# Expert results written to DRAM rows and fetched per token, and an earlier start of the graph layer's inputs

**Profiler page.** One profiled execution on the slowest core, in us unless ns is written; L12 is line 12 of the kernel. 1 busy time (PEld: TensorE's weight loads), 2 busy tenths in 40 slices (PEclk: granted clock), 3 DMA queues, 4 the chain that ended last, 5 costly groups with the idle time before them and its releaser, 6 DMA issues.

```text
span 505.2 us, 6346 instructions
## 1 busy us (share of the span) xinstructions
PE 459.5 (91%) x2294; PEld 365.9 (72%) x2294; DVE 409.2 (81%) x691; ACT 281.7 (56%) x303; POOL 78.7 (16%) x96
## 2 busy tenths in 40 slices
PE   4989779999999998996999989886799999999894
PEld 2745648888888787675899978565488888887773
DVE  8989883888989874865999787875779999977782
ACT  3164444777777664522444355445287787858742
POOL 5421000000000000237676100200000000000000
PEclk9999978999999999997999999979599999999998
DMA  8912643888887737786567144053659888863801
GB/s 289 289 56 60 232 141 149 305 318 306 311 329 284 276 124 320 233 296 190 164 200 255 60 166 167 0 190 122 227 207 341 317 317 328 313 262 136 317 8 43
DMA packets 23348, 109.21 MB, mean 216 GB/s; under 512 B 6204, under 2 KB 6876, under 8 KB 12432
## 3 DMA queue, kind: packets, MB, share of 16 engines
q1 hardware_dynamic: 18112, 93.86, 51.2%
q0 software_dynamic: 4912, 14.84, 9.2%
q10 hardware_dynamic: 288, 0.03, 0.1%
HBM read 106.43 MB, written 2.29 MB: 215 GB/s over the span
## 4 chain that ended last, share of the span: by engine, by line
PE 70%; DVE 16%; DMA 5%; ACT 4%; issue 2%; POOL 1%; DVEq 0%; ACTq 0%; SPq 0%; POOLq 0%
PE bank L1400 14%; PE bank L1401 13%; PE bank L1405 13%; PE bank L1779 3%; PE bank L1781 3%; DVE wlo L851 3%; PE bank L1395 3%; PE bank L1656 2%; PE bank L1393 2%; PE bank L1394 2%; PE bank L1596 2%; DMA node_rows<-A_sb 2%; PE bank L1530 1%; PE bank L1605 1%; DMA raw<-in_weights_dram 1%
## 5 line engine op out<-in xcount | busy, mean ns | idle before, releaser
L851 DVE TENSOR_TENSOR wlo<-raw,whi 128x2048 fp32r<-128x2048 f32 x73 | 165.4, 2287 | 17.6 <-ACT whi L611 16.3
L611 ACT ACTIVATE whi<-raw 128x2048 fp32r<-128x2048 f32 x73 | 137.3, 1911 | 8.2 <-PE bank L1748 8.2
L1400 PE MATMUL bank<-whi,xe_hi 128*128 128x512 f32 x192 | 79.3, 413 | 1.4 <-ACT xe_hi L640 1.4
L1401 PE MATMUL bank<-wlo,xe_hi 128*128 128x512 f32 x192 | 77.4, 403 | 0.0
L1405 PE MATMUL bank<-whi,xe_lo 128*128 128x512 f32 x192 | 52.7, 396 | 0.0
L1400 PE MATMUL bank<-whi,hT_hi 128*128 128x512 f32 (+1 forms) x124 | 46.8, 384 | 1.4 <-ACT hT_hi L663 1.4
L1401 PE MATMUL bank<-wlo,hT_hi 128*128 128x512 f32 (+1 forms) x124 | 45.5, 373 | 0.0
L1400 PEld LDWEIGHTS bank<-whi,xe_hi 128*128 128x128 f32 x192 | 37.3, 194 | 9.9 <-ACT xe_hi L640 1.8
L1401 PEld LDWEIGHTS bank<-wlo,xe_hi 128*128 128x128 f32 x192 | 37.4, 195 | 7.9
L1405 PEld LDWEIGHTS bank<-whi,xe_lo 128*128 128x128 f32 x192 | 36.7, 191 | 8.8
L591 POOL DMA_INDIRECT gath<-node_rows,src_i x34 | 38.8, 1140 | 23.5 <-DVE mp L1318 9.7
(11 more groups left out here) (293 smaller groups left out, 888.9 us busy)
## 6 DMA issues: line engine op xcount, KB each, us to landing
raw<-in_weights_dram SPq DMA_DIRECT2D x85, 1024.0 KB, 5.7
ea<-in_ea_dram SPq DMA_DIRECT2D x8, 256.0 KB
node_rows<-xn POOLq DMA_DIRECT2D x4, 256.0 KB, 2.5
gath<-node_rows,src_i POOLq DMA_INDIRECT x34
x<-in_x_dram SPq DMA_DIRECT2D x1, 512.0 KB, 3.9
gw<-in_L_ffn_gw_dram SPq DMA_DIRECT2D x1, 512.0 KB, 9.2
node_rows<-A_sb POOLq DMA_DIRECT2D x2, 256.0 KB, 7.8
out_dram<-x SPq DMA_DIRECT2D x2, 256.0 KB, 2.7
```

The lines of the kernel that those rows point to most:

```text
L611: act.activation(whi[n % SPL][:, :, :], raw[n % RAW][:, :, :], ACT.Copy).then_inc(hi_cut, 1)
L851: dve.tensor_tensor(wlo[n % SPL][:, :, :], raw[n % RAW][:, :, :], whi[n % SPL][:, :, :].bitcast(f32), ALU.subtract).then_inc(lo_cut, 1)
L1400: pe.matmul(ps, xh[:, blocks + k, :], whi[w % SPL][:, k, cs], start=first and k == 0, stop=False)
L1401: pe.matmul(ps, xh[:, blocks + k, :], wlo[w % SPL][:, k, cs], start=False, stop=False)
```

**Old kernel.**

| what | value |
|---|---|
| median of three runs | 510.08 us |
| profiled execution: time, span | 507.03 us, 505.2 us |
| TensorE (PE) busy | 459.5 us (91%) |
| VectorE (DVE) busy | 409.2 us (81%) |
| ScalarE (ACT) busy | 281.7 us (56%) |
| GpSimd (POOL) busy | 78.7 us (16%) |
| HBM traffic over the span | 215 GB/s |
| chain that ended last, by engine | PE 70%, DVE 16%, DMA 5%, ACT 4% |
| granted TensorE clock, mean | 0.96 |

**Reference program.**

```python
x = x + gnn_diffusion(layernorm(x))          # layer 1: dense 256x256 adjacency, three steps
# layer 2: 8 experts, H = 1024
combine[token, top_idx] = softmax(top_2(softmax(logits)))
out = sum_e combine[:, e] * (gelu(xf @ we1[e] + be1[e]) @ we2[e] + be2[e])
x = x + out
# layer 3: messages over 4352 edges
m   = relu(concat(h[src], edge_attr) @ W1.T + b1) @ W2.T + b2
agg = segment_sum(m, dst)                    # so b2 is weighted by each node's in-degree
x = x + batchnorm(gru(agg, h))
# layer 4: 8 experts, H = 512
y = sum_k rw[:, k] * (lstm_gates(x @ Wi[e_k] + b[e_k]) @ Wo[e_k] + bo[e_k])
x = x + y
```

**Patch.**

- An expert's whole result (unscaled, 128x512) is copied once from PSUM to `y_sb` and stored by GpSimd as 128 rows of a DRAM tensor `y_rows`. After the eighth, four indirect gathers fetch each token's first and second row; VectorE adds them to x with the token's weights (`token_sums`). Only further jobs still use `weighted_sum`. Tokens beyond the slots read a row of zeros.
- `turn_g` for experts 0 and 1, the `GT` of the first eight experts and their slot weights fall away; `turner` shrinks from 24 to 8 columns. The work for token weights, further jobs and `comb` moves from ahead of the loop to steps 1 to 3.
- The output biases are split in three parts and multiplied once in f32r (contraction of 24) at the end of the loop, where they were f32 (contraction of 8) at step 0.
- All bias rows go to DRAM in the kernel's first stage; the GpSimd work on them at the start of layer 3 falls away. The LSTM's bias rows are loaded after the edge gathers.
- The first chunk of layer 3 (W1) is split inside layer 2's last job.
- In-degrees come from the edge counts by a matmul with ones in layer 1, where they were a sum, two scaled identities and a matmul at the start of layer 3.

```diff
-BIAS = GNN_B[1]
+OUT_B = (GNN_B[1], GNN_B[1] + 2 * E * C // P)
+BIAS = OUT_B[1]
...
-TURN = 2 + 2 * WJ
+TURN = 2 + 2 * MORE
...
+        y_rows = nc.dram_tensor("y_rows", (Y_ROWS, D), f32).ap()
...
GpSimd
...
-            pool.wait_ge(rows_out, 16 * 6)
+            for half, part in enumerate((b_hi, b_lo)):
+                kept = y_rows[OUT_ROW + 2 * E * half:OUT_ROW + 2 * E * (half + 1), :].rearrange("r d -> (r d)")\
+                    .rearrange("(i p k) -> p i k", i=2, p=P)
+                pool.dma_start(kept, part[:, OUT_B[0]:OUT_B[1]].bitcast(f32)
+                               .rearrange("p (i k) -> p i k", i=2)).then_inc(rows_out, 16)
+            for half, part in enumerate((b_hi, b_lo)):
+                pool.dma_start(gate_rows(half).rearrange("(p k) -> p k", p=P),
+                               part[:, LSTM_B[0]:LSTM_B[1]].bitcast(f32)).then_inc(rows_out, 16)
+            pool.wait_ge(rows_out, 16 * 10)
...
-            pool.dma_start(b_out[:, :], A["L0_ffn_be2"]).then_inc(bias_in, 16)
+            pool.dma_start(y_rows[ZERO_ROW:ZERO_ROW + 1, :], gb_rows[P - 1:P, 0:D].bitcast(f32)).then_inc(bias_in, 16)
+            load_out(0)
...
+            def keep_y(run, e):
+                pool.wait_ge(run.y_cut, e + 1)
+                pool.dma_start(y_rows[e * P:(e + 1) * P, :], y_sb[:, e % 2, :]).then_inc(y_out[e % 2], 16)
+
             def gathers(run):
...
                         .then_inc(xg_in[e % 2], 16)
+                    if e >= 4:
+                        keep_y(run, e - 4)
+                for e in range(E - 4, E):
+                    keep_y(run, e)
+                pool.wait_ge(idx_ok, (E - 1) * (run.layer + 1))
+                for i in range(2):
+                    pool.wait_ge(y_out[i], 16 * (E // 2) * (run.layer + 1))
+                for n in range(NT):
+                    for k in range(2):
+                        pool.indirect_dma_start(
+                            out=y_tok[:, n, k, :], out_offset=None, in_=y_rows[:, :],
+                            in_offset=bass.IndirectOffsetOnAxis(ap=row_i[:, n, k:k + 1], axis=0)).then_inc(y_in, 16)
...
             root(2)
-            keep_bias(2, LSTM_B, 1)
-            pool.wait_ge(rows_out, 16 * (8 + NT))
-            load_bias(b_rows, 2, LSTM_B, 0, LOW, E)
-            pool.dma_start(b_out[:, :], A["L1_ffn_bo"]).then_inc(bias_in, 16)
-            pool.wait_ge(bias_in, ROWS[1])
-
-            pool.wait_ge(xn_ok, 3 * NT)
+            for n in range(NT):
+                pool.wait_ge(g1["a_sb"], n + 1)
+                pool.dma_start(node_rows[n * P:(n + 1) * P, :], A_sb[:, n, :]).then_inc(g1["a_out"], 16)
...
ScalarE
...
                 def outputs(e):
                     act.wait_ge(*run.used(run.last_out(e)))
-                    act.wait_ge(run.gt_sb, e + 1)
+                    if e < E:
+                        if e >= 2 or run.layer:
+                            act.wait_ge(y_out[e % 2], 16 * (E // 2 * run.layer + e // 2))
+                        act.activation(y_sb[:, e % 2, :], B[7][:, :], ACT.Copy).then_inc(run.y_cut, 1)
+                        return
...
VectorE
...
+                def token_sums():
+                    dve.wait_ge(y_in, 16 * 2 * NT * (run.layer + 1))
+                    for k in range(2):
+                        for n in range(NT):
+                            if k:
+                                dve.wait_ge(sum_ok, 2 * NT * run.layer + n + 1)
+                            dve.scalar_tensor_tensor(out=x[:, n, :], in0=y_tok[:, n, k, :],
+                                                     scalar=tw[:, n, 2 + k:3 + k], in1=x[:, n, :],
+                                                     op0=ALU.mult, op1=ALU.add).then_inc(sum_ok, 1)
...
+                def next_layer():
+                    if run.layer == 0:
+                        cut_lo(run.end)
+
                 def last_outputs(e):
...
                     for h, cs in enumerate(HALVES):
+                        if h == 1:
+                            next_layer()
...
-                for e in range(3):
-                    slots(e)
-                turned_g(0)
+                if run.layer == 0:
+                    choice_weights()
                 build_g(3)
-                more_experts(run.layer + 1)
-                if run.layer == 0:
-                    comb_turned(run.layer + 1)
-                number = dve.value_load(more_i[run.layer][0:1, 0:1], min_val=0, max_val=MORE)
                 for step in range(E):
-                    if step >= 2:
-                        outputs(step - 2)
...
+                    if step == 1:
+                        expert_weights(run.layer + 1)
+                    elif step == 2:
+                        more_experts(run.layer + 1)
+                        number = dve.value_load(more_i[run.layer][0:1, 0:1], min_val=0, max_val=MORE)
+                    elif step == 3:
+                        comb_turned(run.layer + 1)
+                    elif step == E - 2:
+                        token_rows()
...
TensorE
...
+            for a in range(NT):
+                ins = pe.matmul(B[1][:, 0:T], ones[:, :], g0_cnt[:, a, :], start=a == 0, stop=a == NT - 1)
+            ins.then_inc(g1["deg_ps"], 1)
...
                     first_product(step)
-                    if step == 0:
-                        for e in range(3):
-                            turn_g(e)
-                        turn_comb(run.layer + 1)
-                    if step >= 2:
-                        weighted_sum(step - 2)
                     if step + 1 < E:
                         if step >= 1:
                             turn_rows(step + 1)
                         if 3 <= step + 2 < E:
                             turn_g(step + 2)
-                        if step == 0:
-                            biases(run.layer + 1)
+                        if step == 2:
+                            turn_comb(run.layer + 1)
...
-                weighted_sum(E - 2)
...
                 def before(followed):
+                    biases(run.layer + 1, not followed)
+                    second_product(E - 1)
...
-            for n in range(NT):
-                ins = pe.matmul(B[0][:, 0:T], ones[:, :], A_sb[:, n, 0:T], start=n == 0, stop=n == NT - 1)
-            ins.then_inc(g1["deg_ps"], 1)
```

More of the change, by code:

```diff
@@ L208, in build @@
             comb = sb("comb", [P, NT, E], f32, st)
-            combT = sb("combT", [E, T], f32, st)
+            combT = sb("combT", [3 * E, T], f32r, st)
+            comb3 = sb("comb3", [P, NT, 3, E], f32r, st)
+            ohw = sb("ohw", [P, NT, 2, E], f32, st)
+            row_at = sb("row_at", [P, NT, E], f32, st)
+            row_of = sb("row_of", [P, NT, 2, E], f32, st)
+            row_f = sb("row_f", [P, NT, 2], f32, st)
+            row_i = sb("row_i", [P, NT, 2], i32, st)
             posm = sb("posm", [P, NT, E], f32, st)
@@ L222, in build @@
             xnT = sb("xnT", [P, NT, KB, P], f32, st)
-            spare = sb("spare", [P, 2000], f32, st)
+            y_tok = sb("y_tok", [P, NT, 2, D], f32, st)
             gw1 = sb("gw1", [P, KB, 256], f32, st)
@@ L226, in build @@
             gw2 = sb("gw2", [P, 2, E], f32, st)
+            y_sb = sb("y_sb", [P, 2, D], f32, st)
+            b_out = sb("b_out", [3 * E, D], f32r, st)
         with ExitStack() as st:
@@ L250, in build @@
                 rz = sb("rz", [P, NT, 3, D], f32, st2)
-            edge_space = sb("edge_space", [P, 40 * 256], f32, st)
+            edge_space = sb("edge_space", [P, 40 * 256 + 64], f32, st)
             w1e = sb("w1e", [P, D], f32, st)
@@ L373, in lo, with slot_read, y_read @@
                 return (lo_cut, q + 1) if q < self.end else (self.more_lo, q - self.end + 1)
+            def slot_read(self, e):
+                return (idx_ok, (E - 1) * self.layer + e - 1) if e < E else (self.slots, e - E + 1)
+            def y_read(self, e):
+                return e + 1 if e < E else E + 2 * (e - E + 1)
             def gathers(self, e):
@@ L396, in build @@
             "mp", "m_hi", "m_lo", "hot", "sum_ps", "s1_hi", "s1_lo", "agg_ps", "agg", "ag_hi", "ag_lo",
-            "deg_d", "deg_ps", "ones", "warm",
+            "deg_row", "deg_ps", "warm",
             "gi_ps", "z_in", "r", "u", "n_in", "n")}
@@ L405, in build @@
         x_out = sem("x_out")
+        y_out = [sem(f"y_out{i}") for i in range(2)]
+        y_in = sem("y_in")
+        sum_ok = sem("sum_ok")
         last_ps, last_hi, last_lo, tile_ps = (sem(n) for n in ("last_ps", "last_hi", "last_lo", "tile_ps"))
@@ L456, in _ @@
             at = 0
-            for name, rows in (("L0_ffn_be1", E), ("lstm_b", E), ("L1_gnn_b_ih", 1), ("L1_gnn_b_hh", 1)):
+            for name, rows in (("L0_ffn_be1", E), ("lstm_b", E), ("L1_gnn_b_ih", 1), ("L1_gnn_b_hh", 1),
+                               ("L0_ffn_be2", E), ("L1_ffn_bo", E)):
                 n = rows * A[name].shape[1] // P
@@ L512, in _ @@
             root(0)
-            pool.memset(ones[:, :], 1.0).then_inc(g1["ones"], 1)
```

(46 more changed lines are left out.)

155 lines of the change are left out of this document (90 added, 65 removed).

**Effect.** New time over old: 0.9519, so faster.

The changed kernel took 485.85 us (median of four runs, 483.48 to 490.15) against 510.9 us before in the same comparison: a ratio of 0.9519, with a 95% interval from 0.9432 to 0.9605. The profiled executions have spans of 481.7 and 505.2 us, a difference of 23.5 us. The forecast was 478 us, a gain of 32.

A forecast was written before the change was run, and what follows sets the result against it. The prediction took TensorE to bound the expert loops: 14.9 + 1.4 + 14 + 6 - 4 = 32 us gained, so 510 - 32 = 478 us, with a range from 469 to 489.

The forecast's parts named there:

- The weighted sums: Expert loops: sixteen of 17 sums go at 0.93 us each, 14.9 us, plus 1.4 us of waits for y_lo.
- The starts of the loops: Expert loop starts: the 10.4 us combT wait (partly returning) and 7.5 us f32 bias products go, saving 14 us.
- The graph layer: Layer 3: row store starting late behind bias transfers, with early W1 split and in-degree matmul gone, gains 6 us.
- the charge of 4 us for a full DMA: Given back: DMA near full, so some steps wait for weights, plus token gathers in layer 2's tail; 4 us.
- The strongest way to slower: Stores and gathers collide with weight stream; 14 steps wait 3 us each, about 516 us; slower by over 1%: 0.02.

**Why the prediction was right in direction and range, and 8 us too low.**

**The main cause of the gain is that TensorE bounds the expert loops and has less to do and to wait for there: four matmuls less per step, and no wait for the turned weights at the start of a loop.** A regular step went from 14.07 to 13.2 us in layer 2 and from 13.9 to 13.0 in layer 4, and TensorE was busy for all of it both times. With idle matmuls of the same width put back in 14 of the 16 places, and nothing else undone, the kernel took 494.36 us in place of 485.85, its span grew by 10.8 us of the 23.5 gained, and a step of layer 2 was at 14.1 us again. The two starts gained more, 16.7 us, but in several parts, which no run separates.

**The weighted sums were mis-sized.** The prediction counted 16 sums of 0.93 us and 1.4 us of waits for their low parts, 16.3 us. Twelve of the sums, 11.2 us, stood in the later steps of the two loops, and these steps gained 6.3. In layer 4's second to fourth steps VectorE, not TensorE, set the pace, because the routing work was now there, and the prediction had put that work at nothing: one of the steps took 14.57 us, and with that work back ahead of the loop 12.97. Over the twelve steps it took back 4.1 us. The sums of the last experts fell in tails that gained nothing. The loops' other 4.2 us came from their first steps, where no such sum had stood: they went from 15.70 to 13.51 us and from 15.27 to 13.27, as the granted clock was 1.00 in them where it had been 0.83 and 0.84. That is not a sure gain, for layer 4's first step took 14.6 us at 0.88 in four of the six other traces of the changed code.

**The starts of the loops were sized about right, but the clock was left out.** The prediction took 14 us for the wait for the turned weights and the f32 bias products, less what returns and about 1 us for the later product; the two starts gained 16.7, and the later products took 1.3 at the loops' ends. TensorE had waited 10.4 us for the turned weights and spent 7.5 on the products, and 2.5 us of waits for activations are there in their place. The product's new form gave some 6 us by the traces: the f32 products took 3.78 us in layer 2 and 3.77 in layer 4, and the new ones, at a loop's end, 0.66. But part of these 6 us is the clock: behind the waits for the turned weights, 3.5 and 6.9 us, the f32 products ran at a granted clock of 0.50. A layer has two of them, each in two records of the trace, so one took 1.89 us; at the same clock one of the loop's f32r matmuls of 512 columns took 0.43. The Trainium skill, page "FP8 and Floating Point Precision", section "TensorE Precision Notes", says that true FP32 takes four passes through the array; the trace agrees, with its ratio of 4.4. How much each part gave is only partly shown. With the routing work put back ahead of the loops, and the bias product with it in its new form, the starts grew by 5.9 us and the loops shrank by 2.7; but the kernel took 488.39 us, a ratio to the kernel before of 0.9534 against 0.9519, which is not clear of noise, and the starts of runs that left them alone differed by 4.8 us, so the move has no price here. The remaining part, among it the turns and slot work of the first two experts that fell away, was not isolated.

**The graph layer was sized well and its mechanism holds.** It took 6 us, from a store of rows that starts late behind bias transfers; the layer gained 7.0, and with four such transfers put back it lost 8.4 and the kernel took 493.63 us. The prediction also counted the early split of W1 and the dropped in-degree matmul in; they show no gain, as the first rows of the product with W1 were formed 10.9 us after the addition of the bank before and 11.0 us after it now, though no run undid them. One part wasn't named: after TensorE's wait of 3.9 us its clock had been granted at 0.74 for the next 12 us, and without the wait it was 1.00. The edge stage itself, from the first message sum to the last, went from 56.8 to 53.7 us.

**The step that failed is the charge of 4 us for a full DMA.** The prediction said that shorter steps would wait for weights. They didn't: the DMA engines went to 0.97 of a step at 366 GB/s, and TensorE waited 1.1 us in the whole run for split weights of the main stream. What the transfers cost stands in layer 2's tail, which grew by 8.7 us, more than twice the charge. From the copy of the eighth expert's result to the addition of the bank the chain takes 25.8 us: 4.0 for the copy and the store of its rows, 5.5 while GpSimd issues the four gathers, 9.6 for the last of them, 2.7 for VectorE's sums, 3.1 for the two low parts with the split of W1 between them, and 0.9 for the last weighted sum. Runs bear on two of these parts.

First, the last token gather took 9.62 us to land, since layer 3's weight chunks were let go at the same moment; with all four held back until the rows had landed it took 3.50, but ScalarE then stood for the late W1 chunk, and the tail was only 1.7 us shorter. The Trainium skill, page "DMA: Bandwidth & Descriptors", section "Queues, rings and completion order", says that each DMA engine takes packets in turn from the queues that have work for it; the trace agrees in so far as both moved together, at 411 to 422 GB/s and a DMA share of 1.00.

Second, VectorE waits in its own order. The sums of these rows stand ahead of the low parts that TensorE needs for the last weighted sum, so TensorE waited 4.8 us for work that could have been done. With the order of the two exchanged the waits were 0.7 us and the tail 3.0 us shorter, but the same exchange put the sums into the chain of layer 4's end, where the rows had landed long before: from the last low part to the addition it was 3.1 us in place of 1.1. With three of the four chunks held back the tail was 3.4 us shorter.

TensorE also stood 2.8 us ahead of the job's transposes, 2.2 of them beyond the end of the activations they read, and then ran at half clock to about 185 us. That didn't set the length of this tail: with the idle matmuls put back TensorE waited only 0.7 us there and its clock was full to the end of its products, but it then waited 8.4 us for the low parts in place of 4.8, and the tail took 33.7 us in both. It came into the chain, with 2.5 us, once VectorE's order was exchanged. What it stood for is open. Between 175.5 and 179.5 us the trace has one packet on the instruction queue, and the place is the entry of a branch taken on a register. The Trainium skill, page "Runtime: NRT & Kernel Launch", section "Instruction fetch mechanics", says that a taken branch to instructions outside the loaded pages waits for their fetch. That fits, and no run here shows it: the run with the idle matmuls has such a packet too, and its 0.7 us were for the activation.

The two parts that runs bear on overlap, so their 3.4 and 3.0 us aren't to be added, and neither shows in the kernel's time: 483.20 us with three chunks held back and 484.86 with the order exchanged, against 485.85, are not clear of the noise. The rest of the 8.7 us was read from the trace and not undone by a run.

**The range and the rival.** 469 to 489 us held 485.85, in part because misses of both signs met: by the stretches the loops gave 5.8 us less than the sums were counted at and 6.8 us more were given back than charged, while the starts gave 2.7 more and the graph layer 1.0 more. The strongest way to slower, 3 us of waiting in each of 14 steps, did not occur in the regular steps.

**What to carry to other kernels.**

Where one engine is busy for the whole of a repeated step, matmuls taken from it count in full, and small work that is moved into the step counts too as soon as it lifts another engine to the bound: read the chain of the first steps after the move, not only of the regular ones. A result that goes through DRAM ends in a wait on some engine's queue; where it comes late, put it behind what another engine needs, and where it has landed by then, leave it ahead, off the end of the chain; and look for what else is let go to the DMA engines at that moment. Moving such a wait isn't removing it: holding back the weights freed the gather and stopped ScalarE instead.

**What the runs showed of the hardware that was not expected.**

- A short wait of TensorE can cost twice: 3.9 us of standing before the first message sum were followed by 12 us at a granted clock of 0.74, and putting the cause back cost as much after the first sum (4.6 us) as before it (3.8 us). At the starts of the loops waits of 3.5 and 6.9 us were followed by f32 products at a granted clock of 0.50 and by first steps at 0.83 and 0.84.
- DMA engines at 0.97 to 0.98 of a step, 366 to 373 GB/s, fed TensorE without a wait; bursts went to 422 GB/s. The same load made one gather of 128 rows take 9.62 us in place of 3.50.
- TensorE stood 2.3 to 3.2 us at the entry of layer 2's further job in six of the seven traces of the changed code, and not in the seventh, which differs by matmuls ahead of it.
- Layer 4's last job took from 15.8 us at a clock of 1.00 to 18.4 us at 0.82 in traces of the changed code that don't differ in it, so a difference of 2.5 us in the span says nothing of an edit elsewhere.
